# Routed token rows: gathered and transposed on TensorE, or scattered once as fp16 pairs and read through transposing transfers

## The chip, the cores and the metric

The kernel runs on one core of a Trainium2 chip. Its engines work side by side: TensorE (PE in the profile; its weight loads are PEld), VectorE (DVE), ScalarE (ACT), GpSimd (POOL) and the queue of SyncE (SP), which issues plain transfers. The transfers themselves run on 16 DMA engines. The metric is the device time of one execution in microseconds (us); smaller is better.

## The reference

One layer: attention with a second, linear branch, then a layer norm, then a mixture of 8 experts with the best 2 per token, plus a shared expert, then a layer norm.

```python
x = _layernorm(x + attention(x), axis=-1)          # x: 4 x 512 x 256
logits = x @ gate_weight.T                         # 8 experts
topk_w, topk_idx = top_k(softmax(logits), 2)
cw = zeros((T, 8)).at[arange(T)[:, None], topk_idx].add(topk_w / sum(topk_w))
g = silu(einsum('th,efh->tef', x, w_gate)) * einsum('th,efh->tef', x, w_up)
y = einsum('te,teh->th', cw, einsum('tef,ehf->teh', g, w_down))
y = y + (silu(x @ sw_gate.T) * (x @ sw_up.T)) @ sw_down.T
x = _layernorm(x + y, axis=-1)
```

Here T is 2048 tokens, an expert is 176 wide, the shared one 352.

## The kernel before

**Attention.** 16 groups of 4 heads (4 groups for each of the 4 batches b) pass through an outer loop of iterations with 16 units each. A unit holds one maximum product (L920), one score product two iterations later (L938) with its exponential on ACT (L1136), and now and then a value product (L812). All other work is hung on (iteration, unit) places by tables of numbers; `after_loop` writes the order behind the loop in steps k. Every engine walks the same tables in order, and semaphores tie them together. The weights of the experts are loaded by SP from iteration 12 on into the region `linear` (L603 to L618), turned by ACT (L1092) and DVE (L1606) into fp16 pairs (high part and remainder), and a product of two such pairs takes three passes.

**Routing.** When the rows of batches 0 to 2 are normed, DVE works out for each token and each of its two experts a slot in a list sorted by expert (`slot_sb`): round 0 has 31 tiles of 128 slots. Batch 3 makes round 1, with 15 tiles. There are 46 tiles in all (NR).

**How a tile gets its tokens.** SP stores normed rows in DRAM in token order (`x_rows`, L585). To know which token sits in which slot, the inverse of `slot_sb` is made: DVE writes one-hot matrices (L1468 to L1478) and PE multiplies them (L761) into `idx_sb`. POOL gathers the 128 rows of a tile with an indirect transfer (L1176) into a ring of 6. PE transposes the tile (L840, fp32, two 128x128 blocks), ACT copies the result to fp16 (`tile_high`, L1002), DVE makes the remainder (`tile_low`, L1517).

**What a tile does then** (steps t_gu, t_ht, t_y): PE multiplies by the gate and up weights of its expert (L855, 6 products of 352 columns, one bank), ACT applies silu (L1009), DVE multiplies (L1525), PE transposes (L868), ACT and DVE split (L1016, L1531), PE multiplies by the down weights (L880, 6 products), ACT copies out (L1024), SP stores the tile in `y_rows` (L624). In step k PE does t_gu of tile k, t_ht of k-1, the x transposes of k+2 and t_y of k-2.

**The shared expert** is cut into 12 chunks (3 for each batch): PE makes gate and up (L777, 12 products of 512 columns), ACT silu (L988), DVE the product (L1359), and POOL splits it in two (L1164, L1166). 16 `down` stages (L828) on PE end it. Chunks and downs are strewn between the tile steps.

**The end.** When all tiles of a round are stored, POOL fetches the two result rows of each token (`fetch`, L1189, 2 indirect transfers for each 128 tokens), DVE combines them (L1539 to L1546), and the last norm and the stores to `out` follow. 12 of the 16 fetches belong to round 0.

```python
for kind, j in (("t_gu", k), ("t_ht", k - 1), ("t_xt", k + 2), ("t_y", k - 2)):
LATE_CHUNKS_AT = (-2, -2, -1, -1, 0, 1, 2, 3, 4, 33, 35, 37)
FETCH_AT = range(34, 34 + NT - TILES)
```

Of the kernel before, what the change touches and what calls it, by code (L numbers as in the profile page):

```python
# [63 lines left out]
XRING = 6  # L64
# [11 lines left out]
NR = sum(TILE_BOUND)  # L76

EARLY_AT = [
]
EARLY = len(EARLY_AT)  # L80

# [6 lines left out]
def frows(f):  # L88
    return min(P, FS - f * P)
# [50 lines left out]
    1: ("ct0", "ct1"), 2: ("wo0", "wo1"), 3: ("ln_sqrt", "ln_apply"), 5: ("xt0", "xt1"), 6: ("x_high0", "x_high1"), 7: ("logits",),  # L140
# [22 lines left out]
    ("shares", 0): (16, 8), ("pos", 0): (16, 11), ("bases", 0): (16, 12), ("experts", 0): (16, 13), ("picked", 0): (16, 15),  # L163
# [3 lines left out]
LAST_ROUTING = {  # L167
    8: ("centre",), 9: ("expert_exp",), 10: ("weigh",), 11: ("top0",), 12: ("top1",), 13: ("shares",), 15: ("pos",), 16: ("bases",),
    17: ("experts",), 18: ("picked",), 19: ("slots",), 20: ("hi_hot",), 21: ("lo_hot0",), 23: ("idx",),
}  # L170
DOWN_AT = {0: (3, 5, 7, 9), 1: (11, 13, 15, 17), 2: (31, 32, 34, 36), 3: (38, 39, 40, 41)}
LATE_CHUNKS_AT = (-2, -2, -1, -1, 0, 1, 2, 3, 4, 33, 35, 37)
FETCH_AT = range(34, 34 + NT - TILES)
COMBINE_LAG = 3


def after_loop():

    order = [("w_high", (len(WPIECES) - 1, p)) for p in range(WPIECES[-1])]
    for k in range(-2, NR + 2):  # L180
        order += [("w_low", (len(WPIECES) - 1, k + 2))] if k + 2 < WPIECES[-1] else []
        for kind, j in (("t_gu", k), ("t_ht", k - 1), ("t_xt", k + 2), ("t_y", k - 2)):
            if 0 <= j < NR:
                order.append((kind, j))
        if XRING <= k + 2 + XRING < NR:
            order.append(("t_gather", k + 2 + XRING))
        if k == -1:
            order.append(("ot", NG - 1))
        order += [(name, B - 1) for name in LAST_FINISH.get(k, ())]
        order += [(name, 1) for name in LAST_ROUTING.get(k, ())]  # L190
        order += [(part, EARLY + n) for n, at in enumerate(LATE_CHUNKS_AT) if at == k for part in ("shared_gate", "shared_up")]
# [11 lines left out]
def timetable():  # L203
# [22 lines left out]
    for n, places in enumerate(EARLY_AT):  # L226
        for part, (i, u) in zip(("shared_gate", "shared_up"), places):
            put(i, u, part, n)
    for j in range(XRING):
        put(18, 1, "t_gather", j)  # L230
# [3 lines left out]
def stages(i, u):  # L234
# [8 lines left out]
             "wo0", "wo1", "xt0", "xt1", "logits", "maxt", "ot", "pos", "idx")  # L243
# [49 lines left out]
def build_block(nc, x, xT, wqT, wkT, wvT, woT, gate, cos, sin, blockmask, ident, gwT, route, counting,  # L293
# [8 lines left out]
    with ExitStack() as ctx:  # L302
# [11 lines left out]
        ps_gate, ps_up, ps_gu = banks[2], banks[3], banks[0]  # L314
        ps_ys, ps_y, ps_x, ps_h = (banks[n][:, 0:H] for n in (1, 4, 5, 6))

        def gen_bank(s):
# [43 lines left out]
        xg = [spare[:, 2048 + H * n:2048 + H * (n + 1)].bitcast(F16).rearrange("p (j c t) -> p j c t", j=2, c=HC) for n in range(2)]  # L361
# [23 lines left out]
        route_sb = sb("route_sb", [P, NT + E * E + NT + TILE_BOUND[0] + E])  # L385
        steps, before, token, tile_no, rank_sb = (
            route_sb[:, sum(w[:n]):sum(w[:n + 1])] for w in [(NT, E * E, NT, TILE_BOUND[0], E)] for n in range(5))
        count_sb = sb("count_sb", [P, 3, P], F16)
        cw = sb("cw", [P, 2, NT])
        slot_sb = sb("slot_sb", [P, 2, NT], U32)  # L390
        idx_sb = sb("idx_sb", [P, NR], U32)
# [13 lines left out]
        hi_hot = rtmp[:, 400:776].bitcast(F16)  # L405
        chosen = rtmp[:, 776:776 + E * (NT + 1) // 2].bitcast(F16).rearrange("p (n e) -> p n e", e=E)
        posn = rtmp[:, 848:848 + (NT - TILES + 1) * E].rearrange("p (n e) -> p n e", e=E)
        lo_hot = [x[:, n, :].bitcast(F16).rearrange("p (k t) -> p k t", t=P) for x in (
            pq_sb[:, :].rearrange("p (k n) -> p k n", k=2), wq_sb, wk_sb, wv_sb) for n in range(2)]
        lo_hot = [lo_hot[k // 4][:, k % 4, :] for k in range(4 * len(lo_hot))]  # L410
        x_ring = [x[:, n, :] for x in (pq_sb[:, :].rearrange("p (k n) -> p k n", k=2), wq_sb, wk_sb) for n in range(2)]
# [22 lines left out]
        scaled = sem("scaled"); normed_attn = sem("normed_attn"); ones_ready = sem("ones_ready"); init_v = sem("init_v"); init_p = sem("init_p")  # L434
# [4 lines left out]
        hits_ready = sem("hits_ready"); experts_ready = sem("experts_ready"); hot_ready = sem("hot_ready")  # L439
        rows_stored = [sem(f"rows_stored{r}") for r in range(2)]; gathered = [sem(f"gathered{n}") for n in range(XRING)]  # L440
        xt_done = sem("xt_done"); xg_high = sem("xg_high"); xg_low = sem("xg_low"); gu_done = sem("gu_done")
# [5 lines left out]
        act_done = sem("act_done"); gate_taken = sem("gate_taken"); up_taken = sem("up_taken")  # L447
# [68 lines left out]

        def to_read(i, u, late):
# [21 lines left out]
        def _(sp):  # L539
# [29 lines left out]
            for dst, src in ((wo_sb[:], woT.rearrange("(c p) n -> p c n", p=P)),  # L569
                             (x_sb[:], x.rearrange("(n p) h -> p n h", p=P)),  # L570
                             (gw_sb[:], gwT.rearrange("(c p) n -> p c n", p=P)),
                             (route_sb[:], route), (count_sb[:], counting.rearrange("p (k t) -> p k t", k=3))):
# [9 lines left out]
            def store_rows(b):  # L582

                sp.wait_ge(normed_attn, b + 1)
                sp.dma_start(x_rows[b * S:(b + 1) * S, :].rearrange("(n p) h -> p n h", p=P),  # L585
                             x_sb[:, b * TILES:(b + 1) * TILES, :]).then_inc(rows_stored[int(b == B - 1)], 16)

            for i in range(1, NG + 1):
# [6 lines left out]
                if i % 2 == 0 and GB <= i + 2 < NG:  # L595
                    stack_pair((i + 2) // 2)
                if i == NG - 4:
# [21 lines left out]
                if i % GB == 0 and i >= 2 * GB:  # L619
                    store_rows(i // GB - 2)  # L620
            for name, j in AFTER_LOOP:
# [3 lines left out]
                if name == "ln_apply":  # L625
                    store_rows(j)
# [7 lines left out]
        def _(pe):  # L634
# [34 lines left out]
            def banked(s):  # L669
# [111 lines left out]
            def shared_gate(n):  # L781
# [7 lines left out]
                if n >= 1:  # L789
                    pe.wait_ge(gate_taken if n <= EARLY else act_done, n)  # L790
# [901 lines left out]
```

## Time and profile before

| | |
|---|---|
| median of 3 runs | 519.45 us (517.98 to 522.46) |
| the profiled execution | 516.85 us, of which its span is 514.7 us |
| busy, PE / DVE / ACT / POOL | 442.4 / 363.4 / 307.6 / 240.4 us |
| mean granted TensorE clock | 0.943 of full |
| DMA | 45.30 MB in 37039 packets, mean 88 GB/s |
| chain that ended last | PE 59%, DVE 14%, POOL 7%, DMA 6%, ACT 5%, issue 5% |

The span goes from the first to the last instruction. All places in time below are microseconds from the start of this span. The loop of attention ends at about 323 us, tiles run from 340 to 493 us, and the last 20 us are fetches, combining, norm and stores.

### The profile page before, as it was taken

How to read it: one execution, taken by the hardware profiler on the slowest of the kernel's cores; microseconds unless marked ns; L12 is line 12 of the kernel's file. 1: busy time of each engine (PE TensorE's matmuls, PEld its weight loads, DVE VectorE, ACT ScalarE, POOL GpSimd, SP SyncE). 2: the span in 40 equal slices, each digit the busy share in tenths (PEclk: the TensorE clock that was granted, in tenths of full speed). 3: DMA queues.
4: the chain of work that ended last, by engine and by line, in shares of the span. 5: the costliest groups of instructions: out<-in, count | busy, mean ns of one | idle time of the engine just before them, and what ended most of it. 6: DMA issues, size and time to landing. Idle time of an engine off the chain costs nothing.

```text
span 514.7 us, 8881 instructions
## 1 busy us (share of the span) xinstructions
PE 442.4 (86%) x2690; PEld 237.6 (46%) x2690; DVE 363.4 (71%) x839; ACT 307.6 (60%) x629; POOL 240.4 (47%) x260
## 2 busy tenths in 40 slices
PE   5479899999999999997898888798999999997820
PEld 2225343534445535343334332355687866775610
DVE  1878988677886878987795979273446674445985
ACT  0624798588896788873775868532646455442451
POOL 6128943377154881531120430683753343378752
PEclk9859999999999999999797999799999999998965
DMA  5999090900716407129412230200223344334555
GB/s 195 113 124 288 3 120 6 123 5 12 83 32 91 77 1 91 34 41 174 150 37 79 70 86 2 70 25 31 83 76 94 101 120 111 100 99 117 138 142 182
DMA packets 37039, 45.30 MB, mean 88 GB/s; under 512 B 6155, under 2 KB 32363, under 8 KB 36907
## 3 DMA queue, kind: packets, MB, share of 16 engines
q1 hardware_dynamic: 33251, 34.51, 32.9%
q0 software_dynamic: 3744, 10.23, 8.1%
q8 instruction: 24, 0.39, 0.3%
q14 instruction: 20, 0.16, 0.1%
HBM read 21.72 MB, written 10.22 MB: 62 GB/s over the span
## 4 chain that ended last, share of the span: by engine, by line
PE 59%; DVE 14%; POOL 7%; DMA 6%; ACT 5%; issue 5%; SPq 3%; POOLq 0%; ACTq 0%; DVEq 0%
PE bank L812 8%; PE bank L920 8%; PE bank L855 7%; PE bank L938 7%; PE bank L777 5%; PE bank L880 5%; PE bank L828 3%; PE bank L657 3%; DMA linear<-wguT 3%; DVE mx L1635 2%; PE bank L741 2%; SPq L564 2%; PE bank L652 2%; POOL work L1209 2%; PE bank L840 2%
## 5 line engine op out<-in xcount | busy, mean ns | idle before, releaser
L1635 DVE TENSOR_REDUCE mx<-bank 128x1 f32<-128x512 f32 x256 | 164.4, 682 | 32.4 <-PE bank L920 31.7
L1136 ACT ACTIVATE probs_w<-bank 128x512 f32<-128x512 f32 x256 | 143.5, 598 | 46.8 <-PE bank L938 46.5
L920 PE MATMUL bank<-stack 96*128 96x512 bf16 x256 | 98.3, 398 | 11.8 <-DMA stack<-work 10.4
L938 PE MATMUL bank<-stack 99*128 99x512 bf16 x256 | 97.1, 389 | 13.1 <-ACT probs_w L1136 12.4
L812 PE MATMUL bank<-probs_w,v_sb 128*32 128x512 f32 x512 | 70.8, 626 | 0.0
L920 PEld LDWEIGHTS bank<-stack 96*128 96x128 bf16 x256 | 25.7, 101 | 69.6 <-DVE mx L1635 37.1
L855 PE MATMUL bank<-work,stack 128*128 x276 | 49.5, 316 | 4.5 <-DVE stack L1525 2.7
L1009 ACT ACTIVATE stack<-bank 128x176 f32<-128x176 f32 x46 | 14.6, 317 | 59.0 <-PE bank L855 59.0
L938 PEld LDWEIGHTS bank<-stack 99*128 99x128 bf16 x256 | 24.9, 99 | 52.3 <-ACT probs_w L1136 40.4
L1237 POOL CAST mpart<-mneg 16x128 bf16<-16x128 f32 x16 | 4.5, 280 | 83.0 <-DVE mneg L1311 83.0
L880 PE MATMUL bank<-probs_w,stack 88*128 x276 | 38.4, 276 | 0.9 <-DVE stack L1531 0.9
L1209 POOL TENSOR_TENSOR work<-work,cs_sb 128x1024 f32<-128x1024 f32 x12 | 28.0, 2352 | 22.7 <-ACT work L975 22.7
L1189 POOL DMA_INDIRECT v_sb<-y_rows,slot_sb x32 | 30.9, 967 | 13.9 <-issue 7.3
L855 PEld LDWEIGHTS bank<-work,stack 128*128 128x128 f16 x276 | 25.6, 98 | 21.3 <-issue 9.6
L1525 DVE SCALAR_TENSOR_TENSOR stack<-bank,stack 128x176 f32<-128x176 f32 x46 | 15.6, 339 | 28.1 <-ACT stack L1009 27.8
L777 PE MATMUL bank<-xT_sb,work 128*128 128x512 f16 (+1 forms) x144 | 34.3, 391 | 0.5 <-ACT stack L988 0.5
L880 PEld LDWEIGHTS bank<-probs_w,stack 88*128 88x128 f16 x276 | 27.0, 98 | 4.4 <-issue 1.2
L1222 POOL TENSOR_TENSOR c_tok<-c_tok,mem_tok 128x256 f32<-128x256 f32 x16 | 11.7, 733 | 30.6 <-DVE c_tok L1320 30.6
L507 POOL TENSOR_TENSOR linear<-work 128x1024 f32<-128x1024 f32 (+1 forms) x8 | 15.7, 1968 | 19.5 <-ACT work L1116 14.1
L1024 ACT ACTIVATE stack<-bank 128x256 f32<-128x256 f32 x46 | 17.6, 383 | 11.9 <-PE bank L880 11.7
L1176 POOL DMA_INDIRECT pq_sb<-x_rows,idx_sb x16 | 15.5, 968 | 18.3 <-PE bank L840 12.0
L1359 DVE SCALAR_TENSOR_TENSOR stack<-bank,stack 128x512 f32<-128x512 f32 (+1 forms) x12 | 8.3, 690 | 21.5 <-ACT stack L988 16.3
(184 smaller groups left out, 806.7 us busy)
## 6 DMA issues: line engine op xcount, KB each, us to landing
stack<-work SPq DMA_DIRECT2D x96, 128.0 KB, 5.6
y_rows<-stack SPq DMA_DIRECT2D x46, 128.0 KB, 2.5
linear<-wguT SPq DMA_DIRECT2D x5, 704.0 KB, 6.2
xT_sb<-xT SPq DMA_DIRECT2D x4, 512.0 KB, 7.7
x_sb<-x SPq DMA_DIRECT2D x1, 2048.0 KB, 15.6
x_rows<-x_sb SPq DMA_DIRECT2D x4, 512.0 KB, 5.4
out<-x_sb SPq DMA_DIRECT2D x16, 128.0 KB, 3.1
linear<-wdT SPq DMA_DIRECT2D x1, 1408.0 KB
```

What stands on the lines that cost most here:

```text
L507: nc_eng.tensor_tensor(resid[:, cs, :], rot[w][:, cs, :], part[w][0][:, cs, :], ALU.subtract)\
L777: ins = nc.tensor.matmul(dst[0:R, :], ws_sb[:, jw, o:o + R], xpair[b][:, jx, c, :], start=(c == 0 and p == 0), stop=(c == HC - 1 and p == 2))
L812: ins = nc.tensor.matmul(ps_o[32 * h:32 * h + 32, :], v_sb[:, b % 2, t, (G % GB) * HG + h, :], probs[:, (HG * m + h) % 8, :], start=(t == ...
L855: ins = nc.tensor.matmul(ps_gu[:, 0:GU], xg[j % 2][:, jx, c, :], wr_sb[c][:, jw, bass.ds(expert[j] * GU, GU)], start=(c == 0 and p == 0), ...
L880: ins = nc.tensor.matmul(ps_y, ht[j % 2][0:FH, jh, k, :], wd_sb[0:FH, jw, bass.ds(expert[j] * (2 * H) + k * H, H)], start=(k == 0 and p == ...
L920: nc.tensor.matmul(banks[max_bank(n)][:, :], qk[0:KS, 0, i % RING, h, t * P:(t + 1) * P], qk[0:KS, 1, i % RING, h, :], start=True, stop=Tr ...
L938: nc.tensor.matmul(banks[bank][:, :], qk[0:KS + 3, 1, j % RING, h, t * P:(t + 1) * P], qk[0:KS + 3, 0, j % RING, h, :], start=True, stop=T ...
L1024: nc.scalar.activation(y_sb[j % YRING], ps_y, ACT.Copy, scale=1.0 / WSCALE).then_inc(yt_taken, 1)
L1136: nc.scalar.activation(probs[:, n % 8, :], banks[score_bank(n)][:, :], ACT.Exp, scale=SCALE)\
L1189: nc.gpsimd.indirect_dma_start(fetched[n % OUT_RING][k], None, y_rows[0:(FIRST_TILE[r] + TILE_BOUND[r]) * P, :], bass.IndirectOffsetOnAxis ...
L1209: ins = nc.gpsimd.tensor_tensor(prod[:, 2 * n:2 * n + 2, :], rot[w], cs_sb[:, n, :].unsqueeze(1).broadcast_to([P, HC, S]), ALU.mult)
L1635: nc.vector.tensor_reduce(mx[:, i % 2, h * TILES + t:h * TILES + t + 1], banks[max_bank(n)][:, :], AX_X, ALU.max)\
```

## The change

- Each batch of normed rows is split once, in token order, into two fp16 parts side by side (`rows`): the first by ACT (`rows_first`), the second by POOL, or by DVE for the last batch (`rows_second`). A row of 256 fp32 numbers becomes 512 fp16 numbers, the same 1 KB.
- `x_rows` is now in slot order (46 x 128 rows). POOL writes each token's row there twice with indirect writes (`scatter`, 2 for each 128 tokens, 32 in all). Slots that nobody fills must hold zeros, so SP clears the 5.9 MB of `x_rows` in 16 pieces, one for each iteration of the loop (`clear_rows`).
- A tile is read by SP with transposing transfers straight into the fp16 layout (`load_tiles`): 24 loads (22 of two tiles), 4 transfers each, a ring of 4 loads.
- Gone are the one-hot matrices and the inverse (L1468 to L1478, L761), the gathers, the stores of rows in token order, the x transposes with their copy and remainder.
- t_gu uses two banks in turn. 9 of the 12 shared chunks now stand ahead of the first tile, 3 at steps 4, 7 and 10; all downs are done by step 30. The split of a chunk moves from POOL to ACT (`hidden_first`) and DVE (`hidden_second`). The fetches start one step earlier, and the combining follows after 2 steps, not 3.

```diff
+LOADS = [range(j, min(j + 2, FIRST_TILE[r] + TILE_BOUND[r])) for r in range(len(ROUNDS))
+         for j in range(FIRST_TILE[r], FIRST_TILE[r] + TILE_BOUND[r], 2)]
+ZERO_CUTS = [NR * n // NG for n in range(NG + 1)]
...
-    ("slots", 0): (17, 1), ("hi_hot", 0): (17, 3), ("lo_hot0", 0): (17, 5), ("lo_hot1", 0): (17, 7), ("lo_hot2", 0): (17, 9),
-    ("idx", 0): (18, 0),
+    ("slots", 0): (16, 15), ("rows", 0): (14, 8), ("rows", 1): (15, 0),
+    ("rows", 2): (15, 9), ("scatter", 0): (17, 8), ("scatter", 1): (17, 12), ("scatter", 2): (18, 0),
...
-DOWN_AT = {0: (3, 5, 7, 9), 1: (11, 13, 15, 17), 2: (31, 32, 34, 36), 3: (38, 39, 40, 41)}
-LATE_CHUNKS_AT = (-2, -2, -1, -1, 0, 1, 2, 3, 4, 33, 35, 37)
-FETCH_AT = range(34, 34 + NT - TILES)
-COMBINE_LAG = 3
+LEAD = 9
+CHUNKS_AT = (-9, -8, -7, -6, -5, -4, -3, -2, -1, 4, 7, 10)
+SCATTER_AT = {-9: (3, 4), -8: (5,), -7: (6,), -6: (7,), -5: (8,), -4: (9,), -3: (10, 11), 15: (12,), 16: (13,), 17: (14,), 18: (15,)}
+DOWN_AT = {0: (3, 5, 7, 9), 1: (11, 13, 15, 17), 2: (19, 21, 23, 25), 3: (27, 28, 29, 30)}
+FETCH_AT = range(33, 33 + NT - TILES)
+COMBINE_LAG = 2
...
+            def clear_rows(i):
+
+                lo, hi = ZERO_CUTS[i - 1:i + 1]
+                sp.dma_start(x_rows[lo * P:hi * P, :].rearrange("(p n) (k h) -> p (n k) h", p=P, k=2),
+                             zero_sb[:, :].bitcast(F16).unsqueeze(1).broadcast_to([P, 2 * (hi - lo), H])).then_inc(zeroed, 16)
+
+            def load_tiles(n):
+
+                lo, hi = LOADS[n][0], LOADS[n][-1] + 1
+                r = round_of(lo)
+                if n == 0:
+                    sp.wait_ge(score_ready, NG * UNITS)
+                if lo in FIRST_TILE:
+                    sp.wait_ge(scattered[r], 32 * TILES * len(ROUNDS[r]))
+                if n >= XRING:
+                    sp.wait_ge(gu_done, LOADS[n - XRING][-1] + 1)
+                for j in range(2):
+                    for c in range(HC):
+                        o = H * j + P * c
+                        sp.dma_start(xg[n % XRING][:, j, c, 0:(hi - lo) * P], x_rows[lo * P:hi * P, o:o + P], transpose=True)\
+                            .then_inc(loaded[n % XRING], 16)
...
+                pe.wait_ge(loaded[n % XRING], 16 * 2 * HC * (n // XRING + 1))
...
+                if j >= 2:
+                    pe.wait_ge(h_ready, j - 1)
...
+            def hidden_first(n):
+                act.wait_ge(up_taken, n + 1)
+                nc.scalar.activation(hid[n][0:R, 0, :], hfull[n % 2][0:R, :], ACT.Copy).then_inc(hid_high, 1)
...
+            def scatter(n):
+
+                r = int(n >= NT - TILES)
+                pool.wait_ge(slots_ready, r + 1)
+                pool.wait_ge(rows_low, n // TILES + 1)
+                if n == 0:
+                    pool.wait_ge(zeroed, 16 * NG)
+                for k in range(2):
+                    nc.gpsimd.indirect_dma_start(x_rows[0:NR * P, :], bass.IndirectOffsetOnAxis(ap=slot_sb[:, k, n:n + 1], axis=0),
+                                                 rows[n], None).then_inc(scattered[r], 16)
```

The order on SP at iteration 12, where the first expert weights are loaded. `mpart` are the maxima that the scores wait for, `stack<-work` the queries and keys of the next group pair, `linear` takes the weights. Before:

```order
L593 DMA stack<-mpart 1x16x128 x6
L564 DMA stack<-work 16x8x512 x12
L603 DMA linear<-wguT 128x2x704
L606 DMA linear<-wsdT 128x2x256
L607 DMA linear<-wsdT 96x256
L579 DMA linear<-wguT 128x1408
L585 DMA x_rows<-x_sb 128x4x256
```

and with the change:

```order
L635 DMA stack<-mpart 1x16x128 x3
L590 DMA stack<-work 16x8x512 x12
L611 DMA x_rows<-zero_sb 768x1x256
L648 DMA linear<-wguT 128x2x704
L651 DMA linear<-wsdT 128x2x256
L652 DMA linear<-wsdT 96x256
L605 DMA linear<-wguT 128x1408
```

The clearing of a sixteenth of `x_rows` now stands ahead of the weights; the store of rows behind them is gone.

The order on POOL around the end of the loop. `c_tok` is the last sum of a group's attention output. Before:

```order
L1222 TENSOR_TENSOR c_tok<-c_tok,mem_tok 128x4x64 x2
L1176 DMA pq_sb<-x_rows,idx_sb 128x256 x2
L1176 DMA wq_sb<-x_rows,idx_sb 128x256 x2
L1176 DMA wk_sb<-x_rows,idx_sb 128x256 x2
L1176 DMA pq_sb<-x_rows,idx_sb 128x256
L1164 CAST stack<-stack 128x512
L1166 TENSOR_TENSOR stack<-stack 128x512
```

and with the change:

```order
L1252 TENSOR_TENSOR c_tok<-c_tok,mem_tok 128x4x64 x2
L1207 DMA x_rows<-pq_sb,slot_sb 5888x512 x4
L1207 DMA x_rows<-wq_sb,slot_sb 5888x512 x2
L1252 TENSOR_TENSOR c_tok<-c_tok,mem_tok 128x4x64
L1207 DMA x_rows<-wq_sb,slot_sb 5888x512 x2
L1207 DMA x_rows<-v_sb,slot_sb 5888x512 x16
L1257 TENSOR_SCALAR x_sb<-x_sb,std 128x256 x4
```

Before, the first tile needs one gather of POOL; now it needs all 24 indirect writes of round 0, and the sum of the last group stands between them.

The order on PE from the end of the loop to the first tile's L855 (L888 in the change). Before:

```order
L812 MATMUL bank<-probs_w,v_sb 32x512 x4
L840 MATMUL bank<-ident_sb,pq_sb 128x128 x2
L777 MATMUL bank<-xT_sb,work 128x512 x24
L840 MATMUL bank<-ident_sb,pq_sb 128x128 x2
L728 MATMUL bank<-ident_sb,o_sb 128x128 x4
L777 MATMUL bank<-xT_sb,work 96x512 x12
L777 MATMUL bank<-xT_sb,work 128x512 x12
L849 TENSOR_LOAD expert_sb
```

and with the change (the last two rows before the first tile repeat the chunk rows):

```order
L850 MATMUL bank<-probs_w,v_sb 32x512 x4
L815 MATMUL bank<-xT_sb,work 128x512 x12
L771 MATMUL bank<-ident_sb,o_sb 128x128 x4
L815 MATMUL bank<-xT_sb,work 128x512 x12
L777 MATMUL bank<-ident_sb,c_tok 128x128 x8
L815 MATMUL bank<-xT_sb,work 96x512 x12
L784 MATMUL bank<-wo_sb,ct_sb 128x256 x8
L815 MATMUL bank<-xT_sb,work 128x512 x24
L815 MATMUL bank<-xT_sb,work 96x512 x12
```

Nine chunks and the output projection of the last batch stand there now, where before it was four chunks.

## Rows read from the trace of the kernel before

**Rows 1.** The page: busy tenths of 40 slices, and DMA queue totals.
```profile
PE   5479899999999999997898888798999999997820
...
q1 hardware_dynamic: 33251, 34.51, 32.9%
```

**Rows 2.** PE, by shape, 412.8:440.3 (tiles alone): busy, mean ns, idle before.
```profile
L855 PE MATMUL bank<-work,stack 128*128 x72 | 12.8, 314 | 1.8 <-issue 1.0 <-DVE stack L1517 0.4
```

**Rows 3.** Timeline of PE in that stretch: start, length.
```profile
425.54 0.38 PE L840 MATMUL bank<-ident_sb,wq_sb 128*128 128x128 f32 x2
...
425.76 0.82 PE L880 MATMUL bank<-probs_w,stack 88*128 x6
```

**Rows 4.** Stretches: length, busy PE, PEld, DVE, ACT, POOL, granted clock, DMA share, GB/s.
```profile
238.00:240.00 2.00, 2.00 (x17) 1.13 (x10) 1.98 (x5) 0.33 (x1) 0.69 (x2) 1.00 1.16 122
...
242.00:244.00 2.00, 0.00 (x0) 0.00 (x0) 0.00 (x0) 0.00 (x0) 0.00 (x0) 1.00 1.03 380
...
271.00:273.00 2.00, 0.00 (x0) 0.00 (x0) 0.49 (x1) 1.31 (x3) 0.00 (x0) 0.80 0.86 330
273.00:275.00 2.00, 1.98 (x7) 1.20 (x7) 1.06 (x3) 2.00 (x4) 0.00 (x0) 0.50 0.07 28
```

**Rows 5.** Timeline of ACT where the weights land: start, length, idle before.
```profile
244.21 0.79 ACT L1092 ACTIVATE work<-linear 128x704 f16<-128x704 f32 x1 [5.88 <-DMA linear<-wguT]
...
271.69 0.79 ACT L1092 ACTIVATE work<-linear 128x704 f16<-128x704 f32 x1 [3.23 <-DMA linear<-wguT]
```

**Rows 6.** Issues by line: KB each, median us to landing; and one line's minimum, median, maximum.
```profile
y_rows<-stack SPq DMA_DIRECT2D x46, 128.0 KB, 2.5
...
stack<-mpart SPq DMA_DIRECT2D x48, 4.0 KB, 1.7
v_sb<-y_rows,slot_sb POOLq DMA_INDIRECT x32, 2.9
...
DMA to landing us min/median/max: 2.9/5.4/10.8
```

**Rows 7.** Timeline of the loop's end.
```profile
315.25 0.60 PE L728 MATMUL bank<-ident_sb,o_sb 128*128 128x128 f32 x4
...
320.25 0.60 ACT L1136 ACTIVATE probs_w<-bank 128x512 f32<-128x512 f32 x1 [0.33 <-PE bank L938]
...
322.75 0.35 PE L761 MATMUL bank<-feat_q,pq_sb 128*128 128x31 f16 x8 [2.54 <-DVE wk_sb L1478]
...
325.93 3.88 ACT L1092 ACTIVATE probs_w<-linear 88x1024 f16<-88x1024 f32 x4
...
332.04 2.76 PE L777 MATMUL bank<-xT_sb,work 128*128 128x512 f16 x12 [0.49 <-ACT stack L988]
```

**Rows 8.** Timeline of the first tile and of the output projection.
```profile
340.48 1.06 PE L855 MATMUL bank<-work,stack 128*128 x6
...
355.62 1.99 PE L741 MATMUL bank<-wo_sb,ct_sb 128*128 128x256 f32 x8 [1.85 <-DVE mv L1330]
```

**Rows 9.** Timeline: last products of tiles 30 and 32, a store, the first fetch.
```profile
442.70 0.82 PE L880 MATMUL bank<-probs_w,stack 88*128 x6
...
450.25 0.82 PE L880 MATMUL bank<-probs_w,stack 88*128 x6
...
451.52 0.32 SPq L624 DMA_DIRECT2D y_rows<-stack  x1
...
453.22 0.95 POOL L1189 DMA_INDIRECT v_sb<-y_rows,slot_sb  x1 [0.30 <-DMA y_rows<-stack]
454.47 0.95 POOL L1189 DMA_INDIRECT v_sb<-y_rows,slot_sb  x1 [0.30 <-issue]
```

**Rows 10.** Timeline of DVE in a step with a combine, and POOL's first late fetch.
```profile
485.03 0.33 DVE L1525 SCALAR_TENSOR_TENSOR stack<-bank,stack 128x176 f32<-128x176 f32 x1
...
487.54 0.33 DVE L1525 SCALAR_TENSOR_TENSOR stack<-bank,stack 128x176 f32<-128x176 f32 x1
...
496.21 0.94 POOL L1189 DMA_INDIRECT v_sb<-y_rows,slot_sb  x1 [4.12 <-DMA y_rows<-stack]
```

More of the change, by code:

```diff
@@ L63 @@
 WRAW = (0, 4 * FS, 4 * FS + NS * H, 0, 4 * FS + NS * H, 0, 0)
-XRING = 6
+XRING = 4
 YRING = 4
@@ L172 @@
-LATE_CHUNKS_AT = (-2, -2, -1, -1, 0, 1, 2, 3, 4, 33, 35, 37)
-FETCH_AT = range(34, 34 + NT - TILES)
-COMBINE_LAG = 3
-def after_loop():
[L179 to L182, printed above, removed]
+    4: ("centre",), 5: ("expert_exp",), 6: ("weigh",), 7: ("top0",), 8: ("top1",), 9: ("shares",), 10: ("pos",), 11: ("bases",),
@@ new lines @@
+    12: ("experts",), 13: ("picked",), 14: ("slots",),
+}
+LEAD = 9
[4 more added lines that the diff above has]
+COMBINE_LAG = 2
+def after_loop():
+    order = []
+    last = len(WPIECES) - 1
+    for k in range(-LEAD, NR + 2):
+        p = k + LEAD
+        order += [("w_high", (last, p))] if p < WPIECES[last] else []
+        for n, at in enumerate(CHUNKS_AT):
+            if at == k:
+                order += [("shared_gate", n), ("shared_up", n)]
+            if at + 1 == k:
+                order.append(("shared_parts", n))
+        order += [("w_low", (last, p))] if p < WPIECES[last] else []
+        order += [(name, NG - 1 if name == "ot" else B - 1) for name in LAST_FINISH.get(k, ())]
+        if k == 0:
+            order.append(("rows", B - 1))
+        order += [("scatter", n) for n in SCATTER_AT.get(k, ())]
+        if k == -3:
+            order += [("t_load", n) for n in range(XRING)]
+        for kind, j in (("t_gu", k), ("t_ht", k - 1), ("t_y", k - 2)):
@@ L183, in after_loop @@
             if 0 <= j < NR:
                 order.append((kind, j))
[L185 to L189, printed above, removed]
+        order += [("t_load", n + XRING) for n, pair in enumerate(LOADS[:-XRING]) if pair[-1] == k]
         order += [(name, 1) for name in LAST_ROUTING.get(k, ())]
-        order += [(part, EARLY + n) for n, at in enumerate(LATE_CHUNKS_AT) if at == k for part in ("shared_gate", "shared_up")]
@@ L384, in build_block @@
         gw_sb = sb("gw_sb", [P, HC, E])
[L385 to L388, printed above, removed]
+        route_sb = sb("route_sb", [P, NT + E * E + TILE_BOUND[0] + E])
+        steps, before, tile_no, rank_sb = (
+            route_sb[:, sum(w[:n]):sum(w[:n + 1])] for w in [(NT, E * E, TILE_BOUND[0], E)] for n in range(4))
+        count_sb = sb("count_sb", [P, 2, P], F16)
+        zero_sb = sb("zero_sb", [P, H // 2])
         cw = sb("cw", [P, 2, NT])
         slot_sb = sb("slot_sb", [P, 2, NT], U32)
-        idx_sb = sb("idx_sb", [P, NR], U32)
         expert_sb = sb("expert_sb", [P, NR], I32)
@@ L1195, in stage @@
                 name, b = s
-                if name == "shared_up":
-                    hidden_parts(b)
+                if name == "rows" and b < B - 1:
+                    rows_second(pool, nc.gpsimd, b)
+                if name == "scatter":
+                    scatter(b)
                 if name == "fetch":
                     fetch(b)
-                if name == "t_gather":
-                    gather(b)
                 kind, _, of = name.partition("_")
```

204 lines of the change are left out of this document (77 added, 127 removed).

## The prediction

> **What bounds the kernel now.** I read the page first. PE is busy nine tenths or more in nearly all slices from 50 to 490 us [rows 1], so what counts is PE's own work and the places where it stands still. Then, for the places, the waits, and for what a step costs, groups by shape and the timeline.
>
> Three stages matter. In the loop of attention PE stands still twice because ACT waits for expert weights: ACT sat 5.88 us and 3.23 us before its first piece [rows 5], PE did nothing at all from 242 to 244 us and from 271 to 273, and the granted clock afterwards was 0.50, TensorE's lower level [rows 4]. Until 240 us the DMA engines were full at 122 GB/s with the writes of queries and keys; the weights came behind them at 380 GB/s [rows 4]. At the loop's end PE waits 2.54 us for the one-hot matrices, then ACT turns the last weights for 3.88 us, and the second chunk starts only at 332.04 [rows 7]. In the tile stage PE is dense: 12 tiles take 27.5 us, 2.29 each [rows 2]. In the last stage DVE sets the pace: from 485.03 to the next step's start at 487.54 it has hidden product, remainders and combining [rows 10], and POOL's two fetches for each step start 1.25 us apart [rows 9], the same 2.5 us.
>
> **The change, part by part.** Times are on the scale of the profiled execution (span 514.7 us, execution 516.85, so 2.15 around it).
>
> *Clearing, in the loop.* 14 of 16 pieces (up to 393 KB each) stand where nothing follows at once. Two stand ahead of weights that ACT waits for. No row shows such a write. From below: nothing, if the engines take it beside the rest. The nearest row, the 512 KB store of rows, landed in 2.9 us at best, and a transfer of 4 KB takes 1.7 [rows 6]; so 393 KB of such pieces are 0.9 us, and as pieces of 512 bytes instead of 1 KB up to twice that. From above: 393 KB at the 122 GB/s of rows 4, 3.2 us. I take 2.1 for each, and 0.5 for the extra issue the second time: +4.7. The cover would be ACT's slack, and there is none, since ACT already waits there.
>
> *Splitting rows, in the loop.* ACT gets three batches, 1024 elements wide each, at 0.60 us for 512 [rows 7], 3.6 us in all, in gaps of a loop in which ACT is 68% busy. Their cost is between 0 and 3.6; I take +1. POOL's halves have 15 us of slack ahead of the next maxima.
>
> *The loop's end.* Without one-hots and inverse the last value product follows the last exponential (320.85) at once and ends near 322.1. Chunk 0 can start there, because the weight pieces are now taken one for each step. From there PE has 9 chunks of 12 products. A product of 512 columns is 0.217 us apart from the next, so 23.5 us. The sum of the last group, the transposes and the output projection add 0.5, 1.7 and 3.9 (the projection's half is 1.99 [rows 8]), in all 29.5, and I add 1.5 for DVE, which has about as much to do as PE in the first four steps. PE would be at the first tile at 353.1.
>
> *What the first tile waits for.* POOL must issue 24 indirect writes. The trace has only indirect reads: 0.95 us, 1.25 apart [rows 9]. A write could be dearer; cheaper is not likely, as the issue is POOL's own work. I take 1.25. Six can start at about 317, behind the sum of the group whose transposes ran at 315.25 [rows 7], and are out at 324.5. Then stands the last group's sum (L1252). It needs PE's transposes behind chunk 0, then DVE, which first does chunk 0's product (behind silu and a table load on ACT) and 1.2 us of weights: 328.4, plus 0.7 on POOL. 18 writes follow, to 351.6, and the last lands 2.9 us after its start [rows 6], 353.6. Only then does SP issue four transposing transfers, 0.5 us each and 2.5 to land, like a plain store of twice the size [rows 6]: 358.1. So the first tile starts 5.0 us after PE is free, where it now starts at 340.48 [rows 8]. After such a standstill the clock is low for some microseconds, as in rows 4: +1.5.
>
> *Tiles up to the last product of tile 30*, the last of round 0. Now 102.2 us, 340.48 to 442.70 [rows 8, 9]. The x transposes take 0.22 us of PE for each tile (425.54 to 425.76 [rows 3]); 33 of them, -7.3. Two chunks go ahead, -5.2. The projection with its transposes goes ahead, -5.2, and its waits of 1.85 [rows 8] and 0.7, -2.5. Seven downs of 1.0 come in, +7. The second inverse, -0.4. Sum -13.6, so 88.6; I take 89.5, as steps with nothing between them are 0.2 longer and there is no chunk or down behind step 30. The second bank for t_gu removes no wait that the stretch shows except 0.4 us [rows 2].
>
> *The end.* Results reach DRAM 3.8 us after their product's start (450.25; the store starts at 451.52 and takes 2.5 [rows 6, 9]). Now the first fetch starts only at 453.22 [rows 9], eleven microseconds after tile 30's product, because POOL's stages of a late chunk stand ahead of it; with the change nothing does, and it follows after 3.9. Then 12 fetches and combines at 2.5 us, whichever of POOL and DVE one takes: 30 us. The remainder of an x tile leaves DVE (0.41 a step), but POOL's pace keeps it at 2.5. PE alone would need 2.07 (2.29 less 0.22), so it no longer counts. The first combine starts 4.2 us after the first fetch, the last tile is stored 35.7 after it, and from there to the end it is as now 18.5 (a fetch waits for it until 496.21 [rows 10], of 514.7). 54.2 in all, against 61.5 now: the six gathers and three chunks that POOL had in between are gone.
>
> Sum: 358.1 + 89.5 + 3.9 + 54.2 = 505.7, +5.7 for the loop, +1.5 for the clock: 512.9 against 514.7, that is -1.8. Against its own execution 515.0. The median of the runs is 2.6 above that execution, so 517.7; I take 518. The change gives back in the loop and ahead of the first tile (358.1 + 7.2 against 340.5, of which some 12 us is work moved there) what it wins in the tiles and behind them.
>
> **Do the transposing transfers keep up?** This is the one thing that no row shows. A load of two tiles is 1024 pieces of 256 bytes, 64 for each engine. From below: the gather now brings 128 KB a tile with DMA shares near 0.4 and nobody waits. From above: a packet took 81 ns on average (32.9% of 16 engines over 514.7 us, 33251 packets [rows 1]); at that price for each piece a load takes 5.2 us, and two stores of 8 packets an engine 1.3, so 6.5 us for two tiles, where PE takes 5.4 (89.5 over 16.5 pairs) and later 5.0. I take the lower end, since the ring holds eight tiles and the average packet is one of 1 KB, four times a piece.
>
> The Trainium skill, "DMA: Bandwidth & Descriptors", "Latency and other measured facts", gives 261 GB/s for a transposing transfer with a non-contiguous middle dimension. By that a load of 256 KB would take 1.0 us, an estimate, and would never be waited for. The same page, "Specifications", speaks against the change: below 512 bytes a transfer does not reach line rate. Pieces of 256 bytes are what the first rival lives on. No run so far shows either.
>
> **The rivals.** *(a) Transposing loads set the pace, slower.* At 6.5 us for two tiles the 23 loads take 150 us from 358, so the last lands at 508. Its products and store take 7, the end 18.5, the loop and clock 7.2: 541, 28 above the sum. At 6.0 it is 16 above. That is 534 to 546, I say 540. It decides when two tiles' transfers cost more than about 5.2 us. For it: small pieces, never tried here. Against: the four loads in hand, and steps of 2.7 us. Chance 0.2. *(b) Indirect writes dearer than reads.* At 1.8 us apart the 18 writes behind the group's sum take 9.9 us more, all in front of the first tile: 528. For it: they end in DRAM; against: the 0.95 us are POOL's own. Chance 0.12. *(c) The first tile is not waited for and the clears are free, faster.* The DMA side costs PE nothing: -6.5 and -4.7, 507. It decides when the writes have landed by 349. For it: 380 GB/s as soon as the narrow writes end [rows 4]. Against: the group's sum stands in POOL's order behind six writes. Chance 0.2. The forecast has 0.48: within about 6 us of 518.
>
> **Numbers.** Range 507 to 541, from (c) to (a), with the bounds of the clears (0 to 6.9) and of the row splits (0 to 3.6) inside; the likeliest case alone is 512 to 524. One per cent is about what a measurement can tell here. Within it (514.3 to 524.6) lie some eight tenths of the forecast, 0.38. Faster by over 1%: (c) and the forecast's lower edge, 0.28. Slower: (a), (b) and the upper edge, 0.34.
>
> **What would show it.** ACT's two waits for weights grow to about 8.0 and 5.8 us. The last value product ends within 1.5 us of the last exponential. POOL's third pair of writes is followed by a wait for DVE of about 4 us. PE waits about 5 us at the first L888 for a transposing transfer, and at no later one. Steps 35 to 46 take 2.5 us with DVE never idle. A landing of over 5 us for a load, or waits of PE for loads at later tiles, would be (a); writes over 1.25 us apart (b). If PE waits for nothing at the first tile, the middle of the sum is wrong.

## The result, and the profile after

The changed kernel takes 547.7 us (median, 545.91 to 550.9), the kernel before in the same comparison 520.8 (517.98 to 522.46): a ratio of 1.056, 95% interval 1.051 to 1.062. It is slower, and above the stated range of 507 to 541. The profiled execution took 546.5 us with a span of 544.7; the forecast's sum was a span of 512.9.

The page of the kernel after, three of its parts: busy time of each engine, totals of the queues, and the chain that ended last (by engine, then by line).

```profile
PE 438.4 (80%) x2566; PEld 227.0 (42%) x2566; DVE 347.7 (64%) x767; ACT 304.1 (56%) x601; POOL 214.1 (39%) x227
...
PE   5389899999999999986968888849998777756810
...
q1 hardware_dynamic: 69795, 44.44, 39.3%
...
PE 36%; SPq 18%; POOL 13%; DMA 11%; DVE 10%; issue 9%; ACT 4%; POOLq 0%; ACTq 0%; DVEq 0%
SPq L627 12%; PE bank L951 6%; PE bank L850 6%; PE bank L969 6%; POOL x_rows L1207 4%; POOL v_sb L1219 3%; DVE mx L1636 3%; DMA linear<-wguT 3%; PE bank L888 3%; PE bank L700 3%; DMA v_sb<-y_rows,slot_sb 2%; SPq L590 2%; PE bank L695 2%; DMA y_rows<-stack 2%; POOL work L1239 2%
```

Set beside [rows 1], PE's digits in the tile stage are still 9 at first and fall to between 5 and 8 from about 409 us on, where they were 9 almost throughout, and queue q1 carries twice the packets. The chain has a line that no engine's busy time shows: `SPq L627`, 12% of the span, is the issue of the transposing transfers by SP's queue. SP computes nothing, so the page's first part has no row for it. Its own waits tell how full it is. Two of the waits of SP from 361 to 530 us: what it waited for, us in total, times, longest.

```profile
SPq L667 <- ACT stack L1060: 9.5, 6, 3.0
...
SPq L627 <- PE bank L888: 2.8, 3, 1.6
```

From its first transposing transfer at 361.54 to its last at 510.0, SP waits for the work of others for 3.3 us in all: the 2.8 above, and 0.5 of the 9.5 at the stores. The rest of its waits falls behind its last load. The view of that one line, and SP's timeline (start, length, with a group's count at the end):

```profile
L627 SPq DMA_TRANSPOSE stack<-x_rows x96: 1103/1242/2652, 361.5 to 510.0; - x96
```

```profile
361.54 26.97 SPq L627 DMA_TRANSPOSE stack<-x_rows  x20
388.55 1.06 SPq L667 DMA_DIRECT2D y_rows<-stack  x2
389.65 4.96 SPq L627 DMA_TRANSPOSE stack<-x_rows  x4
394.66 1.05 SPq L667 DMA_DIRECT2D y_rows<-stack  x2
395.76 6.38 SPq L627 DMA_TRANSPOSE stack<-x_rows  x4
...
475.44 4.96 SPq L627 DMA_TRANSPOSE stack<-x_rows  x4
```

One transposing transfer holds SP for 1.24 us (median, in ns above), where a plain store takes 0.5. Four of them and two stores are at best 6.1 us for two tiles (389.65 to 395.76). From 389.65 to 475.44 there are 13 such turns: 6.60 us each, because seven of the 96 transfers took 2.0 to 2.7 us (why is not shown) and because of part of the 2.8 us of waits. The first 20 transfers were issued in one piece, 26.97 us, and the first two stores stand behind them. So results stay in SBUF, and ACT finds no free buffer for the next ones. The waits of the kernel after, from 340 to 560 us:

```profile
ACT stack L1060 <- DMA y_rows<-stack: 37.1, 15, 4.7
...
PE bank L913 <- ACT stack L1060: 17.4, 11, 3.1
...
PE bank L888 <- DMA stack<-x_rows: 11.1, 4, 7.1
```

ACT stands 37.1 us for stores, PE 17.4 for ACT, and 11.1 for loads, of which 7.08 at the first tile:

```profile
367.85 1.94 PE L888 MATMUL bank<-work,stack 128*128 x6 [7.08 <-DMA stack<-x_rows]
...
475.54 1.07 PE L888 MATMUL bank<-work,stack 128*128 x6 [2.29 <-DMA stack<-x_rows]
```

The first fetch, at 453.22 before [rows 9], now comes at 489.39, 121.5 us after the first tile's start. The forecast had 93.4 (89.5 and 3.9). That is 28.1 of the 31.8 us by which the span missed the sum.

### The profile page after: what moved, and what is told of

It reads as the page before. It is cut to its first block, busy times and chain, and to the rows that moved or that the text cites. A ratio compares the mean times of both kernels' runs of the same rounds, so it can differ in the third digit from the quotient of the medians.

```text
span 544.7 us, 8539 instructions
## 1 busy us (share of the span) xinstructions
PE 438.4 (80%) x2566; PEld 227.0 (42%) x2566; DVE 347.7 (64%) x767; ACT 304.1 (56%) x601; POOL 214.1 (39%) x227
## 4 chain that ended last, share of the span: by engine, by line
PE 36%; SPq 18%; POOL 13%; DMA 11%; DVE 10%; issue 9%; ACT 4%; POOLq 0%; ACTq 0%; DVEq 0%
SPq L627 12%; PE bank L951 6%; PE bank L850 6%; PE bank L969 6%; POOL x_rows L1207 4%; POOL v_sb L1219 3%; DVE mx L1636 3%; DMA linear<-wguT 3%; PE bank L888 3%; PE bank L700 3%; DMA v_sb<-y_rows,slot_sb 2%; SPq L590 2%; PE bank L695 2%; DMA y_rows<-stack 2%; POOL work L1239 2%
## 5 line engine op out<-in xcount | busy, mean ns | idle before, releaser
L888 PE MATMUL bank<-work,stack 128*128 x276 | 53.3, 333 | 14.3 <-DMA stack<-x_rows 11.1
L913 PE MATMUL bank<-probs_w,stack 88*128 x276 | 40.6, 285 | 18.5 <-ACT stack L1060 17.4
L1060 ACT ACTIVATE stack<-bank 128x256 f32<-128x256 f32 x46 | 17.6, 383 | 52.4 <-DMA y_rows<-stack 37.1
L888 PEld LDWEIGHTS bank<-work,stack 128*128 128x128 f16 x276 | 27.0, 102 | 31.9 <-issue 18.9
L815 PE MATMUL bank<-xT_sb,work 128*128 128x512 f16 (+1 forms) x144 | 32.2, 379 | 0.4 <-ACT stack L1016 0.4
L1538 DVE SCALAR_TENSOR_TENSOR x_sb<-v_sb,cw,x_sb 128x256 f32<-128x256 f32 x32 | 15.4, 483 | 18.2 <-DMA v_sb<-y_rows,slot_sb 17.7
L901 PE MATMUL bank<-ident_sb,stack 128*88 128x128 f32 x92 | 18.3, 282 | 7.0 <-DVE stack L1530 7.0
```

Source lines behind the costliest of these rows:

```text
L815: ins = nc.tensor.matmul(dst[0:R, :], ws_sb[:, jw, o:o + R], xpair[b][:, jx, c, :], start=(c == 0 and p == 0), stop=(c == HC - 1 and p == 2))
L888: ins = nc.tensor.matmul(gu_bank(j)[:, 0:GU], xg[n % XRING][:, jx, c, t:t + P], wr_sb[c][:, jw, bass.ds(expert[j] * GU, GU)], start=(c == ...
L913: ins = nc.tensor.matmul(ps_y, ht[j % 2][0:FH, jh, k, :], wd_sb[0:FH, jw, bass.ds(expert[j] * (2 * H) + k * H, H)], start=(k == 0 and p == ...
```

## The experiments

Each ratio below is to the kernel before, measured again beside the run.

Theory A: SP's issue is the brake. A transposing transfer costs SP 1.24 us by count, whatever it moves, and the stores stand in SP's order behind the loads. Rival A2: the cost goes by bytes. Rival B: the DMA engines are slow with pieces of 256 bytes, and SP only feels it.

**Stores of round 0 by POOL** (`e1_stores_pool`).

```
-                if name == "t_y":
+                if name == "t_y" and j >= FIRST_TILE[1]:
...
+                if name == "t_y" and b < FIRST_TILE[1]:
+                    pool.wait_ge(yt_taken, b + 1)
+                    nc.gpsimd.dma_start(y_rows[b * P:(b + 1) * P, :], y_sb[b % YRING]).then_inc(y_early[b % YRING], 16)
```

> The changed kernel, but the stores of the first 31 tiles' outputs are issued by POOL instead of SP. Theory A (SP's issue is the brake: 1.24 us for each transposing transfer whatever its size, 4 of them and 2 stores take SP 6.1 us for two tiles, against 5.8 us of PE work, and the stores stand behind the loads in SP's order): SP's turn falls to 5.0 us for two tiles, less than PE's 5.8, and ACT no longer waits for stores (37.1 us in all after the change). Tile 30's output comes 89.5 us after the first tile as before, the first fetch near 461, the time 519 to 525 us. Rival B (the DMA engines are the brake, with pieces of 256 bytes, and SP's 1.24 us is back pressure of its queue): no change, 545 to 550 us.

Measured: 531.56 us, ratio 1.022 (1.016 to 1.028). That is better than the changed kernel, but worse than theory A's 519 to 525. SP's timeline in it:

```profile
362.82 114.03 SPq L634 DMA_TRANSPOSE stack<-x_rows  x84
...
478.52 4.97 SPq L634 DMA_TRANSPOSE stack<-x_rows  x4
483.54 1.05 SPq L674 DMA_DIRECT2D y_rows<-stack  x2
```

B falls, since 16 us went without a change to the loads. But A's number was too good as well. 84 transfers in one piece are 1.36 us each, 5.4 for two tiles, because I had reckoned with the least time (4.96) and not the mean. In those 114 us SP waits for others for only 2.0. Round 0 came out nearly clean, with the first fetch at 465.02, 95.9 us behind the first tile (369.13). The loss moved behind it: fetch to end took 64.2 us instead of 55.3. There SP's stores are in its order again and its turn is 6.1 us, against the 5.0 that POOL's fetches allow for two tiles; from 465 us on ACT stands for stores again:

```profile
ACT stack L1067 <- DMA y_rows<-stack: 13.2, 5, 5.0
```

**Four tiles in one transfer, or one** (`e2_wide`, `e3_narrow`).

```
-XRING = 4
+XRING = 2
...
-LOADS = [range(j, min(j + 2, FIRST_TILE[r] + TILE_BOUND[r])) for r in range(len(ROUNDS))
-         for j in range(FIRST_TILE[r], FIRST_TILE[r] + TILE_BOUND[r], 2)]
+LOADS = [range(j, min(j + 4, FIRST_TILE[r] + TILE_BOUND[r])) for r in range(len(ROUNDS))
+         for j in range(FIRST_TILE[r], FIRST_TILE[r] + TILE_BOUND[r], 4)]
```

The narrow kernel has 1 in place of the 4, and a ring of 8; the buffers take the same space in both.

> The changed kernel with four tiles (512 rows) in one transposing transfer instead of two, in a ring of 2 instead of 4: same bytes, half as many transfers. Theory A (1.24 us for each transfer on SP, by count): SP needs 5.0 us of transposing and 2.1 us of stores for four tiles, where PE works 11.5 us; PE waits only for the first tile, 519 to 525 us. Rival A2 (the time on SP grows with the bytes): 2.5 us for each transfer, the time stays at 545 to 550 us. Rival B (the DMA engines are the brake): no change either, 545 to 550 us.

> The changed kernel with one tile (128 rows) in one transposing transfer, in a ring of 8: same bytes, twice as many transfers. Theory A (1.24 us for each on SP, by count): 8 transfers and 2 stores take SP 11.0 us for two tiles, 4.9 more than now for 23 pairs, so some 100 us more: 630 to 655 us. Rivals A2 and B (by bytes, on SP or at the DMA engines): each transfer takes 0.6 us, the time stays near 547 us.

Measured: wide 518.41 us, ratio 0.998 (0.994 to 1.003), just under the 519 to 525 expected; narrow 656.96 in one execution, against 630 to 655 expected. The line of the transfers, first in the wide kernel, then in the narrow one:

```profile
L627 SPq DMA_TRANSPOSE stack<-x_rows x48: 1112/1261/2782, 362.1 to 479.2; - x48
...
DMA to landing us min/median/max: 2.5/2.7/5.1
```

```profile
L627 SPq DMA_TRANSPOSE stack<-x_rows x184: 1093/1232/2062, 362.6 to 619.1; - x184
...
DMA to landing us min/median/max: 2.2/2.4/3.7
```

For 512 rows or 128, SP needs 1.26 or 1.23 us, and landing differs by 0.3. The cost goes by count; A2 and B fall. In the wide kernel SP waits for ACT in between (four stores last 8.91 us here), and PE waits for no load but the first:

```profile
381.99 5.24 SPq L627 DMA_TRANSPOSE stack<-x_rows  x4
387.27 8.91 SPq L667 DMA_DIRECT2D y_rows<-stack  x4
```

```profile
PE bank L888 <- DMA stack<-x_rows: 5.0, 1, 5.0
```

From first tile (368.87) to first fetch (461.95) it takes 93.1 us, near the forecast's 93.4.

**The same transfers without transposition** (`e4_plain`).

```
-                        sp.dma_start(xg[n % XRING][:, j, c, 0:(hi - lo) * P], x_rows[lo * P:hi * P, o:o + P], transpose=True)\
+                        sp.dma_start(xg[n % XRING][:, j, c, 0:(hi - lo) * P].rearrange("p (t n) -> p t n", n=P),
+                                     x_rows[lo * P:hi * P, o:o + P].rearrange("(t p) n -> p t n", p=P))\
```

> The changed kernel with the transposition left out of the 96 transfers: they move the same rows, in the same pieces of 256 bytes, as they lie, so what the tiles compute is another thing and only the time is read. Theory A (the transposition costs SP its time): each transfer takes SP 0.45 to 0.6 us, as its stores do, SP needs 3.0 us for two tiles, PE waits at the first tile alone, which starts 3 us earlier than in the changed kernel: 515 to 522 us. Rival B (pieces of 256 bytes hold the DMA engines): 545 to 550 us, as with the transposition.

Measured: 513.59 us, ratio 0.988 (0.982 to 0.994). Its output is not the layer's, so this is a measure and not a kernel to use.

```profile
L627 SPq DMA_DIRECT2D stack<-x_rows x96: 359/469/1858, 362.7 to 469.8; - x96
...
DMA to landing us min/median/max: 1.8/2.1/3.3
```

The 96 transfers of the same bytes in the same pieces cost SP 0.47 us each instead of 1.24, and they land 2.1 us after the start of their issue. The trace's packet records, averaged, say the same of the movement: both profiles hold 24320 packets of 256 bytes, 17.4 ns each with transposition and 17.6 without. It is the transposition that SP pays for. This is the kernel that the prediction had in mind, with its "0.5 us each": predicted 518, measured 513.6. From first tile (366.30) to first fetch (455.74) it takes 89.4 us, 4.0 under the forecast.

**The clears and the last sum, on the wide kernel.** The last exponential of the loop had moved from 320.25 to 325.96 us (starts), 5.7 as forecast, but not where I had put it. Starts of the maximum rows by SP (L593 before, L635 after) show where. First two lines of the kernel before, then the same places after the change:

```profile
240.88 1.82 SPq L593 DMA_DIRECT2D stack<-mpart  x3
...
288.08 1.77 SPq L593 DMA_DIRECT2D stack<-mpart  x3
```

```profile
243.67 1.85 SPq L635 DMA_DIRECT2D stack<-mpart  x3
...
293.80 1.78 SPq L635 DMA_DIRECT2D stack<-mpart  x3
```

The rows of iteration 1 start 0.9 us later than before (49.56 against 48.65), those of iteration 13 2.8 later, and those of iteration 15 5.7 later. So 0.9 us is there from the start, 1.9 come in iterations 1 to 12, ahead of any expert weight, and 2.9 in iterations 13 and 14, where ACT waits for the weights. For the 1.9, SP's timeline of the kernel after:

```profile
127.68 21.14 SPq L590 DMA_DIRECT2D stack<-work  x12
148.86 0.60 SPq L611 DMA_DIRECT2D x_rows<-zero_sb  x1
149.51 2.18 SPq L635 DMA_DIRECT2D stack<-mpart  x3
```

Twelve transfers of queries and keys hold SP until 148.86 in an even iteration. Then the clear takes 0.60, and only then come rows for which the loop already waits. That happens again at 219.36. I had looked for the clears' cost at the two weight loads alone. Four runs followed: `f1_wide_clears` (two clears in every odd iteration, behind the weight loads, with the zeros' fill behind that of the ones), `f2_wide_lastsum` (last sum on DVE), `f3_all` (both), and `f4_wide_memset` (the fill alone).

```
-                clear_rows(i)
...
+                if i % 2 == 1:
+                    clear_rows(i)
+                    clear_rows(i + 1)
```

```
-                if name == "ot":
+                if name == "ot" and b < NG - 1:
...
+                if s == ("ot", NG - 1):
+                    after_turn(dve, s)
+                    cv = c_tok[:, :, h0 * D:(h0 + HG) * D]
+                    nc.vector.tensor_tensor(cv, cv, mem_tok[:, b // GB % 2, :, h0 * D:(h0 + HG) * D], ALU.add).then_inc(c_sum, 1)
```

> The kernel with four tiles in one transposing transfer, and the clears only in every second iteration of the loop, two at a time and behind the iteration's weight loads, with the zeros' fill on POOL behind the fill of the ones. Theory C (the clears that stand in SP's order right ahead of the next maximum rows and weight loads, and the fill at the start, cost the loop 4.7 of its 5.7 us): the last exponential starts near 322.6 instead of 327.3 us, the time falls by 4.7 us, to 513 to 515 us. Rival (the loop's loss comes from the row splits on ACT and the clears are hidden): the last exponential stays at 326 to 328 us and the time at 518 us. What could spoil it: two clears in one iteration land later than the rows behind them.

> The kernel with four tiles in one transposing transfer, and the sum of the last group computed on DVE instead of POOL. Theory D (POOL stands for 2.9 us in front of that sum and takes 1.1 us for it, with 18 indirect writes queued behind it): the last indirect write and the first tile come 4.1 us earlier (364.8 instead of 368.9 us), the time is 514 to 515 us. Rival (PE would not be free by then, or DVE's extra 0.6 us holds the chunks): less than 2 us gained, 517 to 518 us.

> Three edits on the changed kernel together: four tiles in one transposing transfer, the clears two at a time behind the weights with the zeros' fill later, the last group's sum on DVE. If the terms add: 518.4 less 4.7 less 4.1, 509 to 511 us, 1.5 to 2% below the kernel before. PE is then free 1 us ahead of the first tile's rows. Rival (the terms share one cover, PE's own work up to the first tile): 513 to 515 us.

> The kernel with four tiles in one transposing transfer, and of the edits on the clears only the zeros' fill on POOL behind the fill of the ones. Expected: the first exponentials start 0.9 us earlier than with the fill in front, and the last exponential by the same 0.9 us, near 326.4 us; the clears' share of the loop's loss (3.8 us) stays. Rival (the fill at the start is hidden later): no change at the last exponential.

Measured: `f1` 515.05 us, ratio 0.994 (0.990 to 0.998); `f2` 516.29, 0.991 (0.988 to 0.995); `f3` 512.11, 0.987 (0.981 to 0.992); `f4` 516.74 in one execution. `f1` is at the edge of its forecast, `f2` and `f3` lie between theirs and the rival's: the terms were too large.

In `f1` the maximum rows of the loop stand a constant 0.46 us behind those of the kernel before until iteration 13 (125.37 against 124.91; 241.35 against 240.88), where after the change that gap grew from 0.9 to 2.8. So the clears in odd iterations before it cost nothing. But its last exponential starts at 325.22, where theory C had 322.6: in iteration 13 alone the loop takes 28.7 us (241.35 to 270.08), 4.1 more than the kernel before (240.88 to 265.52). A table of stretches (length, busy PE, PEld, DVE, ACT, POOL, granted clock, DMA share, GB/s), first of the kernel before, then of `f1`:

```profile
250.00:255.00 5.00, 5.00 (x36) 3.58 (x36) 3.69 (x9) 2.28 (x4) 0.72 (x1) 0.83 0.30 88
255.00:260.00 5.00, 4.97 (x29) 1.19 (x24) 5.00 (x9) 4.53 (x9) 0.00 (x0) 1.00 0.14 56
```

```profile
250.00:255.00 5.00, 5.00 (x22) 3.48 (x18) 2.81 (x6) 1.87 (x3) 0.73 (x1) 0.50 0.24 47
255.00:260.00 5.00, 5.00 (x20) 2.04 (x19) 2.28 (x4) 1.76 (x3) 0.00 (x0) 0.50 0.82 258
```

After the wait for weights PE is on 2.4 GHz again before 255 us in one and still on 1.2 at 260 in the other, where its score products of 512 columns take 634 ns instead of 384. PE restarts at 246.03 and at 246.54 us. In stretches of 2 us the granted clock is 1.00 from 252 us on in the kernel before; in `f1` it is 0.50 until 260 and 1.00 from 262 on. In the profiles of `f3` and of the next run the stretch from 255 to 260 has 0.61 and 0.50. From these figures I estimate that some 9 further microseconds at half clock can cost up to 4.5; that is room for the 4.1, and no run shows that it is all of it. Why the clock returns late in just these kernels stays open.

`f4`'s last exponential starts at 325.58. Six profiles of kernels with the same loop and the fill in front have it between 325.96 and 327.91, a spread of 2 us that is more than the 0.9 in question, so the fill's cost is not settled.

`f2` brought 2.1 us between the last exponential and the last indirect write (30.3 instead of the wide kernel's 32.3), not 4.1. POOL no longer stands, but more of its writes are long: what they take above 0.96 us adds up to 3.8 us, where it was 2.0. POOL's timeline in `f2`, and what DVE does meanwhile:

```profile
332.65 1.46 POOL L1207 DMA_INDIRECT x_rows<-wq_sb,slot_sb  x1 [0.30 <-issue]
334.42 1.38 POOL L1207 DMA_INDIRECT x_rows<-v_sb,slot_sb  x1 [0.31 <-issue]
336.11 1.43 POOL L1207 DMA_INDIRECT x_rows<-v_sb,slot_sb  x1 [0.30 <-issue]
```

```profile
334.28 0.68 DVE L1393 TENSOR_TENSOR stack<-stack 128x512 f16<-128x512 f32 x1
334.88 0.68 DVE L1386 SCALAR_TENSOR_TENSOR stack<-bank,stack 128x512 f32<-128x512 f32 x1
335.48 1.21 DVE L1609 SCALAR_TENSOR_TENSOR probs_w<-linear,probs_w 88x1024 f16<-88x1024 f32 x1
```

**Clears early** (`g1_early`): as `f3_all`, but the 16 clears in iterations 3 to 10.

```
-                if i % 2 == 1:
-                    clear_rows(i)
-                    clear_rows(i + 1)
+                if 3 <= i < 11:
+                    clear_rows(2 * i - 5)
+                    clear_rows(2 * i - 4)
```

> Four tiles in one transposing transfer, the last group's sum on DVE, and the clears two at a time in iterations 3 to 10 only, none beside the weight loads of iterations 12 to 16. The run with clears in every second iteration had SP reach iteration 13's maximum rows 2.5 us earlier than with one clear in each, but its PE then ran 10 us at half clock where the kernel before ran 3. Theory C' (clears that share the DMA engines with the weights are the loop's loss; the clock after PE's stall of 5 us is chance): maximum rows of iteration 13 within 1 us of the kernel before (240.9 us), the last exponential at 321 to 323 us, 507 to 512 us. Rival (any clear in the loop costs its share wherever it is): the rows near 243.5, the last exponential at 326, 513 to 515 us.

Measured: 520.43 us, ratio 0.999 (0.995 to 1.002), the rows of iteration 13 at 246.38 and the last exponential at 330.20. Both C' and its rival missed, the rival by being too mild. My theory on the weights falls: there is no clear beside them here, and the loss ahead of them is greater. Iteration 13 again takes 28.8 us (246.38 to 275.15), so `f1`'s 28.7 is not the work of the two clears that stand there. SP's timeline of it, then of `f1`, at the same place:

```profile
148.86 1.34 SPq L611 DMA_DIRECT2D x_rows<-zero_sb  x2
150.24 2.79 SPq L635 DMA_DIRECT2D stack<-mpart  x3
```

```profile
148.43 1.86 SPq L635 DMA_DIRECT2D stack<-mpart  x3
150.34 1.31 SPq L611 DMA_DIRECT2D x_rows<-zero_sb  x2
```

Two clears ahead of late rows cost their 1.34 us of issue, and the three small issues behind them take 2.79 us instead of 1.86. That happens in iterations 6 and 10: the rows of iteration 7 stand 2.3 us behind those of the kernel before, where 0.9 stood until then, those of iteration 13 5.5. In odd iterations, behind the rows and long before the next, they cost nothing. `f3_all` and this kernel have the same 16 clears; only their place differs: 512.11 us there, 520.43 here.

## Why the prediction was wrong

**The step that failed** is "SP issues four transposing transfers, 0.5 us each". No row of before had such a transfer; I took the issue time of a plain store as its price and kept no upper bound. Measured: 1.24 us. It entered twice. Ahead of the first tile it cost 1.8 us (367.85 less 361.54 is 6.3, against 4.5). In the tile stage it never entered at all, since "Do the transposing transfers keep up?" weighed the DMA engines' time and not SP's: four at 1.24 and two stores are 6.1 us for two tiles against the 5.4 of PE that stood in the same paragraph. At 0.5 us a transfer that count would have come to 3.1 us and looked safe; but it would have shown the threshold, since with 1.05 for two stores SP becomes the brake at about 1.1 us a transfer, (5.4 less 1.05) / 4. Rival (a)'s condition, two tiles' transfers dearer than "about 5.2 us", was priced on the DMA engines alone. The wide kernel (transfers halved) and the plain one (transposition gone) both bring the term back: 93.1 and 89.4 us against the forecast's 93.4.

**Rival (a)** named the symptom, loads that set the pace, with 6.5 us for two tiles and 540 us, but by another cause. Its price of 81 ns per piece is refuted: packets of 256 bytes took 17 ns, transfers made of them land in 2.1 to 2.7 us, and the stage has a DMA share of 0.29 between 440 and 480 us. The pace that it took from packets (6.5) and the measured one (6.6) agree by accident. The Trainium skill, "Advanced Engine Details and Errata", section "X-Bar Transpose (TRN2)", says that transposing transfers are as fast as plain ones. For the movement these traces agree (17.4 and 17.6 ns a packet; landing 2.4 us in the narrow kernel and 2.1 in the plain one); for the issue on SP they do not (1.23 and 0.47 us).

**What held.** The loop's shift: +5.7 forecast, 5.71 measured in the profile. But its parts were wrong: ACT's first wait for weights grew from 5.88 to 6.43 [rows 5], not to 8.0, the second to 4.84, not 5.8. That is 2.2 us of the 5.7. Another 1.9 lies in clears ahead of maximum rows in SP's order, 0.9 is there at the first rows already, and the remaining 0.8, in iterations 13 and 14, is not split up. That the sum fits is luck; other executions with the same loop gave 5.9 to 7.7. The loop's end: the value product follows the last exponential at once (326.62), as said. POOL's third pair of writes was followed by a wait for DVE of 2.91 us (about 4 forecast), and the group's sum began at 333.76 (334.1). Indirect writes take 0.96 us, 1.26 apart, so rival (b) is refuted; but three of the 18 behind the sum are long (1.39, 1.84, 2.20), and the last landed at 361.48 instead of 359.3. The end from the first fetch on: 55.3 (54.2), though DVE was not "never idle" in it. Rival (c) is refuted too, as PE did wait at the first tile, 7.08 us where 5 were forecast, although PE itself came 2.0 us late (360.8 against 358.8). The sign "at no later one" failed: three later waits for loads make 4.0 us.

The account of the miss: 4.0 us ahead of the first tile (367.85 against 363.8: 2.2 of late writes, 1.8 of issue), 28.1 in the tiles, 1.1 at the end, less the 1.5 set aside for the clock: all of the 31.8. (The low clock did come, 0.50 from 368 to 372 us; here it is inside the 28.1.)

## What to carry to other kernels

Cost an added transfer on three things: the bytes on the DMA engines, the latency to landing, and the time of the queue that issues it, which no engine's busy share shows; add up one turn of that queue and set it against the turn of the bound engine. Where issue goes by count, make transfers larger, and look at what stands behind them in the queue's order. A new transfer that waits for nothing can still delay the one behind it: put it after the row that the loop waits for. Here these two rules, with the last group's sum moved out of POOL's way, turn the 5.6% loss into a gain of 1.3% (`f3_all`, ratio 0.981 to 0.992). Most of that is the larger transfer: alone it brings 5.6% back to nothing.

## What was not expected of the hardware

- A transposing transfer takes SP 1.23, 1.24 and 1.26 us (medians) for 128, 256 and 512 rows of 128 two-byte columns. A plain one of 256 rows takes 0.47.
- Indirect writes from POOL take 0.96 us, but 1.4 to 2.6 in places. The places recur: 1.84 or 1.85 and then 1.38 to 1.40 us in four profiles with the sum on POOL, 1.46 to 1.48, 1.38, 1.42 or 1.43 and 1.43 in three with it on DVE. So it is not chance. The long ones lie over dense runs of DVE (334.28 to 336.7 above), but not every write over one is long: the one at 339.69 in the changed kernel takes 0.96 while DVE is busy from 339.09 to 341.5. The Trainium skill, "SBUF — State Buffer", section "SBUF: two separate sides", tells of such a mechanism: while DVE runs in a two-port mode, POOL can't write its descriptors. No run here tests whether DVE's operations are the cause, or which of them.
- After PE's wait for weights (5.0 to 5.7 us in all of them) the granted clock from 255 to 260 us was 1.00 in the kernel before and 0.88 after the change, but 0.50, 0.61 and 0.50 in `f1`, `f3` and `g1`. In `f1` the iteration in which that happens is 4.1 us longer. What decides it was not found.
